# A graph block on one core: the step loop written out, edge keys without a mask, row ends in a table, and a ring of six transposed adjacencies

## The chip, the cores and the metric

The kernel runs on one core of a Trainium2 chip. The metric is device time in microseconds (us), the time of one execution; the number that counts is the median of several runs. The engines go by their short names: PE is the matrix engine (PEld its weight loads), DVE the vector engine, ACT the scalar engine, POOL is GpSimd, SP the engine that issues the transfers here.

## The reference, cut to what matters

There are 64 graphs of 128 nodes with 128 features, and `adj` holds the edge values (zero where there is no edge).

```python
h = relu(layernorm(x))
# first layer, for every graph: a filter for every edge value e = adj[i, j]
g = exp(coeff * (e[:, :, None] - offsets) ** 2)          # 64 offsets
Wf = (softplus(g @ W1.T + b1) - ln2) @ W2.T + b2
Wf = Wf * adj[:, :, None]
y = sum_j (h @ Wa.T)[j] * (Wf * adj[:, :, None])[i, j]
x = x + (softplus(y @ Wd1.T + bd1) - ln2) @ Wd2.T + bd2
# second layer, two steps of the same product
h = relu(layernorm(x))
for _ in range(2):
    h = swish((adj @ h) @ W + b)
x = x + h
```

The kernel does the first layer only for the places of `adj` that are not empty. It lists a graph's edges in up to 1280 slots (10 tiles of 128).

## The kernel before, in words

**Steps.** All engines run the same sequence of steps `b` from -5 to 71, one graph per step in a deep pipeline: in step `b` the edges of graph `b` are listed, the filters of graphs `b-2` and `b-3` are worked out, their messages are summed for `b-3` and `b-4`, and the dense rest of the first layer and the two products of the second follow 5 to 8 steps behind. Work on pairs of graphs is split over an even and an odd step. Each step has ten slots `t`, one per tile. `steps` (the helper that every engine calls) writes out steps -5 to 11, runs steps 12 to 55 as eleven turns of a loop with four steps in each, and writes out steps 56 to 71. Inside the loop the step number lives in a register, so the counts that waits compare with, and the addresses in DRAM, are computed by register instructions on each engine. `Batch` hides the difference. `settle` is one semaphore increment that stands between some waits and the instruction behind them.

**Listing the edges.** The adjacency `adj` of a pair is loaded (SP), transposed on PE and copied to `adjT` by DVE (L654, even steps, t = 4; two buffers). POOL forms `maskN` from the loaded adjacency (L970); a product with a triangular matrix makes of it the running count of edges of each row, `rank` (DVE, L658). Its last column (`deg`, L662) gives through two small products the first and the last slot of each row, `oo` (L672, odd steps, t = 2; two buffers). From `rank`, `oo` and a mask of the non-empty places `maskT` (POOL, L985) DVE forms the key of each place, its slot number or zero (L678, odd steps, t = 5, one instruction for each graph of the pair):

```python
v.scalar_tensor_tensor(parts[q.pp][:, k, 0, :], rank[:, k, :],
                       oo[q.pp][:, 0, k:k + 1], maskT[:, k, :],
                       ALU.add, ALU.mult).then_inc(S["key_d"], 1)
```

Right behind it (t = 6) `most`, the largest row end so far, is brought up to date (L683). It is read once near the end, in `find_flags` (L740), which decides whether a second, general program must run instead; it does not run for this input.

**Expanding.** From the row ends DVE makes `Qend` and `Qbeg` (L603, L606; t = 3), POOL subtracts them in two halves to `Q`, which says for every slot to which row it belongs (L960). PE multiplies `Q` with `parts` (key, high and low part of `adjT`, of `rf`): each slot then has its row's keys, adjacency and features. ACT copies the keys (`Ksb`, L839) and the features (`Gsb`, L842) out of PSUM, DVE picks the slot's own place by comparing the key with the slot number and multiplying by the adjacency (`Wsc`, L584, `list_edges`). PE may expand further tiles only when that is done (`w_d`). All of PE's products go through a helper and have line L381.

**Later uses of the transposed adjacency.** POOL squares it to `adjQ` for the bias (L1025). For the second layer, six and seven steps later, POOL copies it to `adjL` (L1030, odd steps) and from there to `adjM` (L993, even steps); both products of the second layer (`hn_p1`, `hn_p2`) read `adjM`.

**Around them on the queues.** POOL, odd step: parts of `rf`, `rfb`, `Q`, `xb` (L1022), `adjQ`, `adjL`. POOL, even step: `maskN`, the deviations of the two normalizations (L942 to L949), `Q`, `maskT`, parts of `adjT` (L932, L934), `adjM`, `res`. DVE, odd step, in order from t = 3: `Qend`, `Qbeg`, `ds`, `zsig` (L626), `Wsc` and messages, `hs`, the two keys, `most`, `Wsc` and messages. ACT, odd step, from t = 5: `zgate` (L821, waits for `zsig`), `dabs`, `hid`, `dexp`, `ex`, `Ksb`, `Gsb`, `rf` (L894). PE's second-layer product in t = 8 of an odd step needs the PSUM bank that ACT empties with `rf`.

Of the kernel before, what the change touches and what calls it, by code (L numbers as in the profile page):

```python
# [22 lines left out]
P = 128  # L36
# [11 lines left out]

# [7 lines left out]

class Batch:


    def __init__(self, k, c):  # L60
        self.k, self.c = (0, 4 * k + c) if isinstance(k, int) else (k, c)
        self.static = isinstance(k, int)

    def __add__(self, d):
        return Batch(self.k, self.c + d)

    @property
    def n(self):
        return self.c if self.static else 4 * self.k + self.c

    @property
    def pair(self):

        return self.c // 2 if self.static else 2 * self.k + self.c // 2

    @property
    def half(self):

        return self.c // 4 if self.static else self.k + self.c // 4

    @property
    def p4(self):
        return self.c % 4

    @property
    def p2(self):
        return self.c % 2

    @property
    def pp(self):  # L90

        return (self.c // 2) % 2

    def within(self, nb):
        return not self.static or 0 <= self.c < nb


def wait(eng, sem, count):

    if not (isinstance(count, int) and count <= 0):  # L100
        eng.wait_ge(sem, count)


def settle(eng, S):


    eng.sem_inc(S["settled"], 1)


def build(nc, x, adj, packed, rows, slots, out):  # L110
# [4 lines left out]
    with ctx:  # L115
# [6 lines left out]
        def sem(name):  # L122
# [3 lines left out]

# [22 lines left out]

# [12 lines left out]
        adjT = [sb(f"adjT{k}", [P, 2, P]) for k in range(2)]  # L162
# [25 lines left out]

        xpost = [sb(f"xpost{k}", [P, 2, P]) for k in range(2)]
        xb = sb("xb", [P, 2, P])  # L190
        adjL = [sb(f"adjL{k}", [P, 2, P]) for k in range(2)]
        adjM = [sb(f"adjM{k}", [P, 2, P]) for k in range(2)]
# [23 lines left out]

# [3 lines left out]

# [15 lines left out]
            adjTp adjT_d ahi adjS_d maskN_d maskT_d rank_d rank_c deg_d offs_d oo_d key_d most_d  # L236
            Qe_d Qb_d Q_d kx_d w_d et_d erow_d dsq_d gau_d x_d ex_d hid_d gw_d gc_d msg_d y_mm
            yT_d dp ds_d abs_d dexp_d dln_d dsp_d ep xb_d adjL_d adjM_d x2_d bn2_d mv2_d rs2_d nm2_d h2_d
# [6 lines left out]


# [21 lines left out]

# [3 lines left out]
        def last_pair(o):  # L272

            return o.static and o.c == NB - 2
# [12 lines left out]

# [21 lines left out]


        ROUNDS = [slice(0, 3 * P), slice(3 * P, HALF)]
        ROUND_SLOT = [4, 6]


        @block.sync
        def _(sp):
            def load_x(q):

                wait(sp, S["h1_d"], 2 * q.pair - 2)
                settle(sp, S)  # L320
# [3 lines left out]
            def load_adj(q):  # L324
# [3 lines left out]
                settle(sp, S)  # L328
# [3 lines left out]
            def step(b):  # L332
                if b.static and b.c == -5:
                    load_x(Batch(0, 0))
# [3 lines left out]
                if b.static and b.c == -4:  # L338
# [3 lines left out]
                if b.static and b.c == -4:  # L342
                    sp.dma_start(row_bc[:, :], rows.to_broadcast((P, R_ALL))).then_inc(S["row_in"], 16)
                if b.p2 == 1 and (b + -3).within(NB):
                    q = b + -3
                    wait(sp, S["xb_d"], q.pair - 1)
                    settle(sp, S)
# [3 lines left out]
                if m.within(NB):  # L351

                    sp.wait_ge(S["erow_d"], m.n + 1)
                    settle(sp, S)
# [3 lines left out]
                    settle(sp, S)  # L358
                    wait(sp, S["dsq_d"], m.n - 1)
                    settle(sp, S)  # L360
# [6 lines left out]
                if b.p2 == 1 and o.within(NB):  # L367
                    sp.wait_ge(S["res_d"], o.pair + 1)
                    settle(sp, S)
# [6 lines left out]


        @block.tensor
        def _(pe):
# [8 lines left out]
            pe.wait_ge(S["w_cast"], 7)  # L388

            def first_product(e, c):  # L390

                if c == 0:
# [3 lines left out]
                    pe.wait_ge(S["erow_d"], min(rows, NB) if e.static else rows)  # L396
                    pe.wait_ge(S["oo_d"], min(pairs, NB // 2) if e.static else pairs)
# [44 lines left out]
            def rows_and_offsets(b):  # L442
                m, q = b + -1, prep_pair(b)

                wait(pe, S["oo_d"], min(q.pair, NB // 2) if b.static else q.pair)
# [35 lines left out]
            def rest_products(b, t):  # L481
# [15 lines left out]
                if b.p2 == 1 and s.within(NB) and t == 8:  # L497
                    pe.wait_ge(S["st_d"], 2 * d + 1)
                    bank_free(pe, b, "hn2")
                    both(lambda k: mm(psA[:, k, :], hs[1][:, k, :], adjM[s.pp][:, k, :])).then_inc(S["hn_p2"], 1)  # L500
# [11 lines left out]
            def step(b):  # L512
                if b.static and b.c == FLAGS_STEP + 1:
# [3 lines left out]
                for t in range(0, TILES, 2):  # L517
# [4 lines left out]
                    if b.within(NB) or e.within(NB):  # L522
                        read = TILES * b.n + t - 2
                        wait(pe, S["w_d"], min(read, TILES * NB) if b.static else read)
# [21 lines left out]

        @block.vector
        def _(dve):
            v = nc.vector
            v.memset(most[:, :], 0.0).then_inc(S["w_cast"], 1)  # L550
# [11 lines left out]
            dve.wait_ge(S["w_cast"], 7)  # L562

            def moments(c, xt, bn, mv, s_bn, s_mv, stage):
# [5 lines left out]
                if stage == 1:  # L570
                    dve.wait_ge(s_bn, 2 * c + 2)
                    settle(dve, S)
# [23 lines left out]
            def column_bounds(m, t):  # L596

                if t == 3:
                    if m.static and m.c == 0:
# [3 lines left out]
                    v.tensor_scalar(Qend[:, :], iota[:, :], oo[m.pp][:, 1, m.p2:m.p2 + 1], None, ALU.is_gt)\  # L603
                     .then_inc(S["Qe_d"], 1)
                if t == 3:
                    v.tensor_scalar(Qbeg[:, :], iota[:, :], oo[m.pp][:, 0, m.p2:m.p2 + 1], None, ALU.is_gt)\  # L606
# [26 lines left out]
            def prep_vectors(b, t):  # L633
# [13 lines left out]
                if b.p2 == 0:  # L647
                    if t == 4:
                        dve.wait_ge(S["adjTp"], c + 1)
                        wait(dve, S["adjL_d"], c - 1)  # L650
                        wait(dve, S["adjS_d"], c - 1)
                        wait(dve, S["adjQ_d"], c - 1)
                        wait(dve, S["maskT_d"], c - 1)
                        v.tensor_copy(adjT[q.pp][:, :, :], psA).then_inc(S["adjT_d"], 1)  # L654
# [8 lines left out]
                else:  # L663
                    if t == 2:
# [3 lines left out]
                        wait(dve, S["key_d"], 2 * c - 2)  # L668
                        wait(dve, S["Qb_d"], 2 * c - 2)
                        wait(dve, S["Qe_d"], 2 * c - 2)  # L670
                        wait(dve, S["most_d"], c - 1)
# [641 lines left out]
```

## Time and profile before

| what | value |
|---|---|
| runs | 847.63, 847.87, 848.08 us; median 847.87 us |
| profiled execution | span 847.2 us from its first to its last instruction (no other time of it is given) |
| PE busy | 776.8 us, 92% |
| DVE, ACT busy | 702.2 us (83%), 691.4 us (82%) |
| POOL busy | 546.8 us (65%) |
| TensorE clock | mean granted 0.979 of full speed |
| transfers | 39.87 MB, mean 47 GB/s |

How to read it: the profile is one execution by the hardware profiler. Times are us from the first instruction unless marked ns. Register, branch and semaphore instructions are not counted as busy. A matmul's end is modelled, so a busy PE need not be at its peak.

### The profile page before, as it was taken

What the parts mean: (1) busy time and instruction counts of PE and PEld (TensorE: products, weight loads), DVE (VectorE), ACT (ScalarE), POOL (GpSimd) and SP (SyncE); (2) the same over time, 40 slices, a digit from 0 to 9 for tenths busy, and PEclk for the clock granted to TensorE, in tenths of its full rate; (3) what the DMA queues carried; (4) which work ended last, traced back from release to release, by engine and by line L of the source; (5) the groups of instructions that cost most, each with busy time, mean ns of one, the idle gap of its engine ahead of it and who ended that gap; (6) DMA issues with size and microseconds to landing.
All of it is one profiled execution on the core that took longest, in us unless ns stands there. A gap on an engine that the chain in (4) does not pass through costs nothing. (4 is left out here: it accounts for less than half of the span.)

```text
span 847.2 us, 24819 instructions
## 1 busy us (share of the span) xinstructions
PE 776.8 (92%) x5638; PEld 671.6 (79%) x5638; DVE 702.2 (83%) x2898; ACT 691.4 (82%) x1697; POOL 546.8 (65%) x803
## 2 busy tenths in 40 slices
PE   2799999999999999999999999999999999999972
PEld 1578888888888888888888888888888888888762
DVE  3768888898888889888888988888898888888652
ACT  2577889888888988889898888989888898888853
POOL 4756766766686676668767666876766687665210
PEclk9889999999999999999999999999999999999995
DMA  3111110111111011111101211110111111101100
GB/s 102 30 51 51 52 56 27 57 59 44 47 56 56 25 53 56 46 45 56 56 27 52 56 47 44 56 56 28 51 56 48 43 57 52 43 27 45 51 7 12
DMA packets 46814, 39.87 MB, mean 47 GB/s; under 512 B 4784, under 2 KB 38192, under 8 KB 46768
## 3 DMA queue, kind: packets, MB, share of 16 engines
q1 hardware_dynamic: 46768, 39.35, 15.7%
q8 instruction: 18, 0.29, 0.1%
q14 instruction: 28, 0.23, 0.1%
HBM read 34.81 MB, written 4.52 MB: 46 GB/s over the span
## 5 line engine op out<-in xcount | busy, mean ns | idle before, releaser
L381 PE MATMUL psT<-parts,Q 128*128 128x384 f32 (+1 forms) x1280 | 271.1, 335 | 12.3 <-DVE Wsc L584 5.7
L584 DVE SCALAR_TENSOR_TENSOR Wsc<-Ksb,cst,psT 128x128 f32<-128x128 f32 x640 | 196.1, 344 | 71.9 <-ACT Gsb L842 69.2
L960 POOL TENSOR_TENSOR Q<-Qbeg,Qend 128x640 fp32r<-128x640 f16 x128 | 182.3, 1445 | 58.1 <-DVE Qbeg L606 32.1
L381 PEld LDWEIGHTS psT<-wT,hid 128*128 128x128 f32 x1280 | 168.5, 190 | 57.0 <-issue 56.1
L381 PEld LDWEIGHTS psT<-parts,Q 128*128 128x128 f32 x1280 | 194.6, 193 | 21.6 <-issue 14.0
L381 PE MATMUL psT<-wT,hid 128*128 128x128 f32 x1280 | 208.1, 285 | 1.1 <-DVE msg L592 0.7
L381 PE MATMUL psY<-Wsc,msg 128*128 128x128 f32 x1280 | 196.7, 276 | 0.0
L592 DVE SCALAR_TENSOR_TENSOR msg<-psT,eT,Gsb 128x128 f32<-128x128 f32 x640 | 193.8, 344 | 1.6 <-PE psT L381 1.2
L381 PEld LDWEIGHTS psY<-Wsc,msg 128*128 128x128 f32 x1280 | 170.9, 192 | 1.6
L942 POOL TENSOR_SCALAR tt<-mv 128x2 f32<-128x2 f32 x64 | 25.5, 398 | 193.7 <-DVE mv L574 191.4
L839 ACT ACTIVATE Ksb<-psT 128x256 f32<-128x256 f32 x320 | 122.5, 383 | 16.5 <-PE psT L381 14.0
L842 ACT ACTIVATE Gsb<-psT 128x256 f32<-128x256 f32 x320 | 124.6, 389 | 0.0
L788 ACT ACTIVATE ex<-psX,cst 128x768 f32<-128x768 f32 (+1 forms) x128 | 101.1, 790 | 12.1 <-PE psX L381 10.3
L792 ACT ACTIVATE hid<-ex,half_c 128x768 f32<-128x768 f32 (+1 forms) x128 | 106.4, 831 | 0.1
L381 PE MATMUL psX<-gau,wT 64*128 64x384 f32 (+1 forms) x512 | 104.8, 487 | 0.7 <-DVE msg L592 0.7
L381 PE MATMUL psM<-adjM,hs 128*128 128x128 f32 x256 | 42.9, 292 | 31.8 <-ACT rf L894 23.2
L381 PEld LDWEIGHTS psM<-adjM,hs 128*128 128x128 f32 x256 | 34.8, 197 | 37.3 <-issue 31.2
L381 PEld LDWEIGHTS psX<-gau,wT 64*128 64x128 f32 x512 | 39.0, 186 | 25.5 <-issue 23.0
L821 ACT ACTIVATE zgate<-zsig 128x256 f32<-128x256 f32 x64 | 27.2, 426 | 35.8 <-DVE zsig L626 35.8
L918 ACT ACTIVATE dsq<-eb,cst 128x640 f32<-128x640 f32 x64 | 55.0, 860 | 0.6 <-DMA eb<-edge_values 0.6
L812 ACT ACTIVATE zabs<-zs 128x256 f32<-128x256 f32 x64 | 26.4, 412 | 35.5 <-DVE zs L622 35.5
L626 DVE SCALAR_TENSOR_TENSOR zsig<-zs,zln 128x256 f32<-128x256 f32 x64 | 49.6, 775 | 6.3 <-ACT zln L817 6.3
(96 smaller groups left out, 1351.9 us busy)
## 6 DMA issues: line engine op xcount, KB each, us to landing
eb<-edge_values SPq DMA_DIRECT2D x128, 160.0 KB, 3.1
xin<-in_x SPq DMA_DIRECT2D x32, 128.0 KB, 2.4
adjin<-in_adj SPq DMA_DIRECT2D x32, 128.0 KB, 2.7
xpost<-in_x SPq DMA_DIRECT2D x32, 128.0 KB, 2.7
out<-res SPq DMA_DIRECT2D x32, 128.0 KB, 2.6
edge_values<-erow SPq DMA_DIRECT2D x64, 5.0 KB
cst<-in_packed SPq DMA_DIRECT2D x1, 582.5 KB, 4.2
iota<-in_slots SPq DMA_DIRECT2D x1, 320.0 KB, 5.7
```

The lines of the kernel that those rows point to most:

```text
L381: return nc.tensor.matmul(o, a, b, start=start, stop=stop)
L584: v.scalar_tensor_tensor(Wsc[b.p4][:, t * P:(t + 1) * P], Ksb[:, (b.p2 + c) % 2, t % 2, :], tcol[:, t:t + 1], psT[:, bank(b, t), 1, :], AL ...
L592: v.scalar_tensor_tensor(msg[:, u % 5, :], psT[:, bank(b, t), 3, :], eT[e.p4][:, u:u + 1], Gsb[e.p4][:, u * P:(u + 1) * P], ALU.mult, ALU. ...
L626: v.scalar_tensor_tensor(zsig[:, :, :], zs[:, :, :], 0.0, zln[:, :, :], ALU.min, ALU.subtract)\
L788: a(exp_at, psX[:, :, 0:part.stop - part.start], ACT.Exp, bias=b1c).then_inc(S["ex_d"], 1)
L792: a(hid_at, exp_at, ACT.Ln, bias=half_c[:, :], scale=0.5).then_inc(S["hid_d"], 1)
L812: a(zabs[:, :, :], zs[:, :, :], ACT.Abs).then_inc(S["zabs_d"], 1)
L821: a(zgate[:, :, :], zsig[:, :, :], ACT.Exp).then_inc(S["zgate_d"], 1)
L839: a(Ksb[:, (b.p2 + h) % 2], psT[:, k:k + 2, 0, :], ACT.Copy)
L842: a(Gsb[b.p4][:, (t - 1) * P:(t + 1) * P].rearrange("p (k n) -> p k n", k=2), psT[:, k:k + 2, 2, :], ACT.Copy).then_inc(S["gc_d"], 1)
L918: a(dsq[:, :], eb[m.p2][:, :], ACT.Square, bias=neg_off).then_inc(S["dsq_d"], 1)
L960: g.tensor_tensor(Q[m.p2][:, part], Qbeg[:, part], Qend[:, part], ALU.subtract)\
```

## The change

The loop is written out: all 77 steps stand in the program, no engine keeps a step number in a register, and `Batch` holds a plain number. The `settle` increments of the main program go (the general program keeps its own). The mask `maskT` goes: a key is now the row's running count plus its first slot for empty places too, where the adjacency by which `Wsc` is multiplied is zero. `oo` becomes one table for all pairs, so it waits for no reader; `most` goes, and `find_flags` takes the largest of the table's 64 row ends at once. `adjT` has six buffers; both second-layer products read them, and the copies `adjL` and `adjM` go. The copy to `adjT` now waits for the second-layer products of six pairs before.

```diff
+RING = 6
 class Batch:
-    def __init__(self, k, c):
-        self.k, self.c = (0, 4 * k + c) if isinstance(k, int) else (k, c)
-        self.static = isinstance(k, int)
+    def __init__(self, n):
+        self.n = n
...
-        adjT = [sb(f"adjT{k}", [P, 2, P]) for k in range(2)]
+        adjT = [sb(f"adjT{k}", [P, 2, P]) for k in range(RING)]
-        maskT = sb("maskT", [P, 2, P], BF16)
-        oo = [sb(f"oo{k}", [P, 2, 2]) for k in range(2)]
-        most = sb("most", [P, 2])
+        oo = sb("oo", [P, 2, NB // 2, 2])
-        adjL = [sb(f"adjL{k}", [P, 2, P]) for k in range(2)]
-        adjM = [sb(f"adjM{k}", [P, 2, P]) for k in range(2)]
...
         def steps(eng, step):
-            for n in range(-5, 12):
-                step(Batch(0, n))
-            with eng.Fori(3, NB // 4 - 2) as k:
-                for c in range(4):
-                    step(Batch(k, c))
-            for n in range(NB - 8, NB + 8):
-                step(Batch(0, n))
+            for n in range(-5, NB + 8):
+                step(Batch(n))
...
-                    pe.wait_ge(S["adjM_d"], d + 1)
+                    pe.wait_ge(S["adjT_d"], d + 1)
-                    both(lambda k: mm(psA[:, k, :], hs[0][:, k, :], adjM[s.pp][:, k, :])).then_inc(S["hn_p1"], 1)
+                    both(lambda k: mm(psA[:, k, :], hs[0][:, k, :], adjT[s.pair % RING][:, k, :])).then_inc(S["hn_p1"], 1)
...
-                        wait(dve, S["adjL_d"], c - 1)
-                        wait(dve, S["adjS_d"], c - 1)
-                        wait(dve, S["adjQ_d"], c - 1)
-                        wait(dve, S["maskT_d"], c - 1)
-                        v.tensor_copy(adjT[q.pp][:, :, :], psA).then_inc(S["adjT_d"], 1)
+                        wait(dve, S["hn_p2"], c - RING + 1)
+                        wait(dve, S["adjS_d"], c - RING + 1)
+                        wait(dve, S["adjQ_d"], c - RING + 1)
+                        v.tensor_copy(adjT[c % RING][:, :, :], psA).then_inc(S["adjT_d"], 1)
...
-                        dve.wait_ge(S["maskT_d"], c + 1)
                         wait(dve, S["kx_d"], 2 * TILES * (c - 1))
                         for k in range(2):
-                            v.scalar_tensor_tensor(parts[q.pp][:, k, 0, :], rank[:, k, :],
-                                                   oo[q.pp][:, 0, k:k + 1], maskT[:, k, :],
-                                                   ALU.add, ALU.mult).then_inc(S["key_d"], 1)
-                    if t == 6:
-                        wait(dve, S["most_d"], c)
-                        v.tensor_tensor(most[:, :], most[:, :], oo[q.pp][:, 1, :], ALU.max)\
-                         .then_inc(S["most_d"], 1)
+                            v.tensor_scalar(parts[q.pp][:, k, 0, :], rank[:, k, :], oo[:, 0, c, k:k + 1], None,
+                                            ALU.add).then_inc(S["key_d"], 1)
...
-                v.tensor_tensor(bound[:, 3:4], most[:, 0:1], most[:, 1:2], ALU.max).then_inc(S["bound_d"], 1)
+                v.tensor_reduce(bound[:, 3:4], oo[:, 1, :, :].rearrange("p c k -> p (c k)"), AX.X, ALU.max)\
+                 .then_inc(S["bound_d"], 1)
...
-                    g.tensor_scalar(maskT[:, :, :], aT, 0.0, 0.0, ALU.is_equal, ALU.is_equal).then_inc(S["maskT_d"], 1)
...
-                    g.tensor_copy(adjM[r.pp][:, :, :], adjL[r.pp][:, :, :]).then_inc(S["adjM_d"], 1)
...
-                    g.tensor_copy(adjL[r.pp][:, :, :], adjT[r.pp][:, :, :]).then_inc(S["adjL_d"], 1)
```

## Rows read from the trace of the kernel before

**Rows 1.** First part of the page: engines' busy us, share of the span, instructions.
```profile
PE 776.8 (92%) x5638; PEld 671.6 (79%) x5638; DVE 702.2 (83%) x2898; ACT 691.4 (82%) x1697; POOL 546.8 (65%) x803
```

**Rows 2.** Windows: length, busy PE, PEld, DVE, ACT, POOL (instructions); PE clock, DMA, GB/s.
```profile
120.82:145.02 24.20, 23.40 (x178) 20.55 (x177) 21.59 (x93) 21.36 (x54) 16.96 (x25) 1.00 0.18 52
638.48:663.53 25.05, 24.09 (x178) 20.79 (x177) 21.40 (x91) 21.46 (x54) 17.57 (x27) 1.00 0.17 48
712.17:736.38 24.21, 23.43 (x179) 20.56 (x178) 21.59 (x93) 21.36 (x55) 17.27 (x26) 1.00 0.16 45
145.02:712.17 567.15, 545.52 (x4050) 475.49 (x4049) 499.07 (x2073) 492.86 (x1220) 396.91 (x576) 1.00 0.16 49
```

**Rows 3.** Waits of the whole span: what waited, for what: us in total, times, longest.
```profile
PE psM L381 <- ACT rf L894: 23.2, 27, 1.0
```

**Rows 4.** Timeline of a written-out odd step: start, us, what, idle before it.
```profile
715.55 2.95 POOL L960 TENSOR_TENSOR Q<-Qbeg,Qend 128x640 fp32r<-128x640 f16 x2 [1.44 <-DVE Qend L603]
...
716.08 1.16 DVE L626 SCALAR_TENSOR_TENSOR zsig<-zs,zln 128x256 f32<-128x256 f32 x1
...
717.27 0.42 ACT L821 ACTIVATE zgate<-zsig 128x256 f32<-128x256 f32 x1 [1.18 <-DVE zsig L626]
...
720.13 0.39 ACT L894 ACTIVATE rf<-psM 128x256 f32<-128x256 f32 x1
...
720.66 0.68 PE L381 MATMUL psM<-adjM,hs 128*128 128x128 f32 x4 [0.78 <-ACT rf L894]
...
722.10 0.35 DVE L584 SCALAR_TENSOR_TENSOR Wsc<-Ksb,cst,psT 128x128 f32<-128x128 f32 x1 [0.35 <-ACT Gsb L842]
```

**Rows 5.** Groups by line: count, busy us, mean ns; idle before.
```profile
L985 POOL TENSOR_SCALAR maskT<-adjT 128x256 bf16<-128x256 f32 x32 | 41.2, 1288 | 2.7 <-DVE adjT L654 2.7
L678 DVE SCALAR_TENSOR_TENSOR parts<-rank,oo,maskT 128x128 fp32r<-128x128 f16 x64 | 37.1, 618 | 0.0
L683 DVE TENSOR_TENSOR most<-most,oo 128x2 f32<-128x2 f32 x32 | 18.5, 579 | 0.0
L1030 POOL COPY adjL<-adjT 128x256 f32<-128x256 f32 x32 | 12.6, 395 | 0.0
```

**Rows 6.** Timeline of the first steps: DVE, POOL, PE.
```profile
18.11 0.68 DVE L606 TENSOR_SCALAR Qbeg<-iota,oo 128x1280 f16<-128x1280 f16 x1
...
19.34 2.84 POOL L960 TENSOR_TENSOR Q<-Qbeg,Qend 128x640 fp32r<-128x640 f16 x2
...
21.02 2.47 PE L381 MATMUL psT<-parts,Q 128*128 128x384 f32 x8 [1.74 <-DVE parts L678]
...
33.70 2.80 POOL L960 TENSOR_TENSOR Q<-Qbeg,Qend 128x640 fp32r<-128x640 f16 x2 [0.95 <-DVE Qend L603]
...
34.02 2.63 DVE L678 SCALAR_TENSOR_TENSOR parts<-rank,oo,maskT 128x128 fp32r<-128x128 f16 x2
36.58 0.56 DVE L683 TENSOR_TENSOR most<-most,oo 128x2 f32<-128x2 f32 x1
...
37.82 2.47 PE L381 MATMUL psT<-parts,Q 128*128 128x384 f32 x8 [2.81 <-DVE Wsc L584]
...
58.54 0.35 DVE L683 TENSOR_TENSOR most<-most,oo 128x2 f32<-128x2 f32 x1
...
60.09 0.83 PE L381 MATMUL psT<-parts,Q 128*128 128x384 f32 x4 [0.79 <-DVE msg L592]
...
82.05 0.82 PE L381 MATMUL psT<-parts,Q 128*128 128x384 f32 x4 [0.27 <-DVE msg L592]
```

**Rows 7.** Timeline, the same stretch: a small cast beside POOL's Q, and ACT's copy.
```profile
25.93 2.77 POOL L960 TENSOR_TENSOR Q<-Qbeg,Qend 128x640 fp32r<-128x640 f16 x2
...
28.06 0.66 DVE L662 CAST deg<-rank 128x2 bf16<-128x2 f16 x1
...
35.33 0.38 ACT L842 ACTIVATE Gsb<-psT 128x256 f32<-128x256 f32 x1
```

**Rows 8.** DMA queues in 120.82 to 145.02 us: packets, MB, share of 16 engines.
```profile
q8 instruction: 2, 0.03, 0.6%
```

More of the change, by code:

```diff
@@ L332, in step @@
             def step(b):
-                if b.static and b.c == -5:
-                    load_x(Batch(0, 0))
+                if b.n == -5:
+                    load_x(Batch(0))
                     sp.dma_start(cst[:, :], packed).then_inc(S["w_in"], 16)
@@ L337, in step @@
                     load_adj(b + 4)
-                if b.static and b.c == -4:
+                if b.n == -4:
                     sp.dma_start(iota[:, :], slots.to_broadcast((P, T))).then_inc(S["iota_in"], 16)
@@ L394, in first_product @@
                     rows, pairs = e.n + 2, e.pair + 2 + e.p2
-                    pe.wait_ge(S["erow_d"], min(rows, NB) if e.static else rows)
-                    pe.wait_ge(S["oo_d"], min(pairs, NB // 2) if e.static else pairs)
+                    pe.wait_ge(S["erow_d"], min(rows, NB))
+                    pe.wait_ge(S["oo_d"], min(pairs, NB // 2))
                 wait(pe, S["ex_d"], 2 * e.n + c)
@@ L443, in rows_and_offsets @@
                 m, q = b + -1, prep_pair(b)
-                wait(pe, S["oo_d"], min(q.pair, NB // 2) if b.static else q.pair)
+                wait(pe, S["oo_d"], min(q.pair, NB // 2))
                 if m.within(NB):
@@ L499, in rest_products @@
                     bank_free(pe, b, "hn2")
-                    both(lambda k: mm(psA[:, k, :], hs[1][:, k, :], adjM[s.pp][:, k, :])).then_inc(S["hn_p2"], 1)
+                    both(lambda k: mm(psA[:, k, :], hs[1][:, k, :], adjT[s.pair % RING][:, k, :])).then_inc(S["hn_p2"], 1)
                 s, d = b + -Z2_STEP, (b + -Z2_STEP).pair
@@ L512, in step @@
             def step(b):
-                if b.static and b.c == FLAGS_STEP + 1:
+                if b.n == FLAGS_STEP + 1:
                     pe.wait_ge(S["flags_d"], 1)
@@ L523, in step @@
                         read = TILES * b.n + t - 2
-                        wait(pe, S["w_d"], min(read, TILES * NB) if b.static else read)
+                        wait(pe, S["w_d"], min(read, TILES * NB))
                     if e.within(NB):
@@ L598, in column_bounds @@
                 if t == 3:
-                    if m.static and m.c == 0:
+                    if m.n == 0:
                         dve.wait_ge(S["iota_in"], 16)
@@ L981, in even_step @@
                     pool.wait_ge(S["adjT_d"], c + 1)
-                    aT = adjT[q.pp][:, :, :]
-                    wait(pool, S["key_d"], 2 * c)
-                    settle(pool, S)
-                    g.tensor_scalar(maskT[:, :, :], aT, 0.0, 0.0, ALU.is_equal, ALU.is_equal).then_inc(S["maskT_d"], 1)
+                    aT = adjT[c % RING][:, :, :]
                     split(parts[q.pp][:, :, 1, :], parts[q.pp][:, :, 3, :], aT, S["ahi"], S["adjS_d"], c,
                           lambda: wait(pool, S["kx_d"], 2 * TILES * (c - 1)))
-                r = b + -4
-                if r.within(NB):
-                    pool.wait_ge(S["adjL_d"], r.pair + 1)
-                    wait(pool, S["hn_p2"], r.pair - 1)
-                    settle(pool, S)
-                    g.tensor_copy(adjM[r.pp][:, :, :], adjL[r.pp][:, :, :]).then_inc(S["adjM_d"], 1)
                 o = b + -Z2_STEP
@@ L1024, in odd_step @@
                 if r.within(NB):
-                    g.tensor_tensor(adjQ[r.pp][:, :, :], adjT[r.pp][:, :, :], adjT[r.pp][:, :, :], ALU.mult)\
+                    g.tensor_tensor(adjQ[r.pp][:, :, :], adjT[c % RING][:, :, :], adjT[c % RING][:, :, :], ALU.mult)\
                      .then_inc(S["adjQ_d"], 1)
-                    wait(pool, S["adjM_d"], c - 1)
-                    settle(pool, S)
-                    g.tensor_copy(adjL[r.pp][:, :, :], adjT[r.pp][:, :, :]).then_inc(S["adjL_d"], 1)
             def step(b):
```

63 lines of the change are left out of this document (22 added, 41 removed).

## The prediction

> **What bounds the kernel now.** I first read the shares of busy time [rows 1]: PE 92%, DVE and ACT 83 and 82%, POOL 65%. An average doesn't say who sets the pace, so I cut the span by windows at the same product of every second step, the squared adjacency in slot 2 of an odd step, which stands at 120.82, 145.02, 712.17 and 736.38 us. Each window of [rows 2] but the last is one pair of steps, that is two graphs. The reader is to see three things there. In a pair that is written out already, PE is busy for 23.40 of 24.20 us, and the pairs at 120.82 and 712.17 us take 24.20 and 24.21 us, 590 us apart. All these pairs have the clock at 1.00, the level of 2.4 GHz, so the clock tells none of them apart. And the stretch from 145.02 to 712.17 us, which holds the loop, takes 567.15 us for 23 pairs, 24.66 us each; the pair at 638.48 us, in which a turn of the loop ends, takes 25.05 us. The work is the same; what differs is that counts come from registers and that there is a branch back.
>
> PE's own idle time in a pair is some 0.8 us. The waits show nearly all of it in one place: the second-layer product of odd steps waits for ACT's copy `rf`, 23.2 us in 27 waits [rows 3]. The timeline of a written-out odd step tells why [rows 4]: DVE's `zsig` stands beside POOL's `Q` and takes 1.16 us; ACT's `zgate` waits 1.18 us for it; ACT then works through its queue without a break up to `rf`, and PE has stood for 0.78 us. The keys and `most` come behind `zsig` on DVE, and are in none of these links.
>
> **The loop written out.** It covers steps 12 to 55; the 46 steps, 23 pairs, from 145.02 to 712.17 us have its entry and exit in them: 567.15 us [rows 2]. Written out, 23 pairs by the 24.20 us of [rows 2] are 556.6 us. **Term: -10.5 us.** Bounds: an optimist lets it cost no more than PE's busy 23.40 us a pair (another -18.4 us, which would need the wait for `rf` gone too); a pessimist keeps all the loop's time (0). I take the straight pairs, because they are the same code with the same work at both ends of the loop, and agree to 0.01 us. The written-out pairs still hold the `settle` increments; they are beside DVE's, POOL's and SP's work, none of which PE waits for in these pairs but through `zsig`, and I give their removal nothing. Their cover is the idle time of POOL ahead of `Q` (1.44 us) and DVE's wait for `Gsb` (0.35 us) [rows 4]; since they are removed, losing that cover could only add a gain.
>
> **The instructions removed in a steady pair.** On POOL a mask of 1.29 us and two copies (0.40 us for `adjL`, taken for `adjM` too) go, 2.1 us for each pair [rows 5]. POOL stood idle for 1.44 us ahead of `Q`, until DVE's row ends came [rows 4]: it will stand longer, and `Q` starts when it did. **Term: 0.** On DVE `most` (0.58 us) goes and two keys (0.62 us each) become another operation [rows 5]. DVE waits 0.35 us for `Gsb` shortly behind them [rows 4], and PE's wait ahead of that is for `rf`. **Term: 0** in the steady state, whatever the new key costs down to nothing, and up to about 0.3 us more than before; behind that point `Wsc` would be late, and PE's next expansion with it. The ring: the two products read the same 128 by 128 operand from another buffer, and their new wait is for a copy made eight steps earlier (`the copy `adjM` was ready two steps ahead); PE gains or loses nothing. The new wait of DVE's copy to `adjT` (even step, slot 4) is for the second product of the pair six back, which PE issued in slot 8 three steps earlier, some 30 us; with fewer buffers `adjT`, and behind it `rank`, `deg` and messages on DVE's queue, would wait for PE. On SP waits lose an increment each and addresses no longer come from registers; SP's transfers aren't moved in its queue.
>
> **The first steps.** Here DVE is late, and PE waits for it. In step 1 the two keys take 2.63 us beside POOL's `Q` (from 33.70 us, 2.80 us), `most` 0.56 us more, and PE stands for 2.81 us [rows 6]. How long does the new key take there? It isn't in the trace. Bounds: it may be held by POOL exactly as the old one (no gain), or run freely in well under 0.3 us, so that the next `Wsc` starts when `Gsb` is there, at 35.33 + 0.38 = 35.71 us [rows 7], against 36.58 + 0.56, about 37.1 us [rows 6]: 1.4 us. The nearest row is another operation with one SBUF source: the cast of `deg`, two elements wide, takes 0.66 us from 28.06 us, to 28.72 us, while `Q` runs from 25.93 to 28.70 us [rows 7]. It ended when `Q` ended. So I take the key as held, and only `most` as gained: 0.5 us in step 1. In step 3 `most` leaves 0.3 us earlier (its 0.35 us overlaps its neighbour) of a wait of 0.79 us, in step 5 the whole wait of 0.27 us goes [rows 6]. At the start PE's first expansion waits 1.74 us for the keys, and these go with `Q` at 19.34 us [rows 6]; the mask ahead of that on POOL (1.29 us on the mean [rows 5]) is gone, but `Q` then waits for DVE's row ends, ready at 18.11 + 0.68 = 18.79 us [rows 6]. That bounds the gain by 0.55 us; I take half of it, 0.3 us, since DVE and POOL meet there too. **Term: 0.5 + 0.3 + 0.3 + 0.3, -1.4 us, between 0 and -2.7 us** (with free keys 1.4 in step 1, the whole 0.79 and 0.27 us in steps 3 and 5, and 0.3 at the start). What is late next in steps 1 and 3 is still `Wsc`, behind the keys.
>
> A rule bears on that choice. The Trainium skill, page "SBUF — State Buffer", section "Who interferes with whom", says that a `tensor_scalar` can run in a mode that needs the port pair shared with GpSimd, and that whoever comes second is then blocked for the whole instruction. By it the mask's removal buys the keys no freedom; the cast's row agrees. Were the key outside that mode, the page would let it run beside `Q`, and the sum would be that of the free keys.
>
> **The end.** `find_flags` reduces 64 row ends rather than comparing two columns; its wait is over long before. **Term: under +0.1 us.**
>
> **Sum.** -10.5 - 1.4 + 0.1 = -11.8 us. The profiled execution's span is 847.2 us, so the span comes to 835.4 us. The median of the runs, 847.87 us, stands 0.7 us above the span, and the same work lies around it afterwards: **836.1 us**.
>
> **Rivals.**
>
> *Free keys.* The new key doesn't touch what POOL holds. Then the first steps give 2.7 us: 847.87 - 10.5 - 2.7 + 0.1 = 834.8 us. Against it stands the cast's row; for it, that 16-bit numbers become 32-bit ones here, which no row shows. 20%.
>
> *The wait for `rf` closes.* If `zsig` no longer stood beside `Q`, the 23.2 us of [rows 3] would go too: about 813 us. Both are still released by the same DVE instructions in the same slot, and nothing between them is taken away. 4%.
>
> *The gain isn't there.* PE's pairs may be paced by something that the loop only hides, or the change does away with less than the register work, so that the time stays within 2 us of 847.9 us. The straight pairs speak against it; they differ from the new ones only in having the extra POOL and DVE work. 4%.
>
> *Slower: instructions arrive late.* The loop's code stays put, whereas 44 written-out steps must be brought in from memory. In one straight pair one instruction queue moved 2 packets, at 0.6% of 16 engines by 24.2 us: 2.3 us, about 1.2 us each [rows 8]. At 1.5 packets a pair (an estimate: some pairs have one) the 23 pairs have about 34. If each stopped its engine for its whole length, that is 41 us: 877 us. It decides from 0.35 us a packet, where the 11.8 us are used up. Against it: that very pair took 24.20 us [rows 2], so nothing stopped for its packets. 4%.
>
> **How the numbers follow.** The forecast has 68%, free keys 20%, and the other three 4% each. Forecast and free keys, with half a microsecond for the straight pairs and the bounds of the first steps, reach from 833.5 to 838.5 us; I let it end at 839.0 us, for a part of the loop's cost that stays on other engines. A measurement of this kernel tells about 0.2% (1.7 us) from no change. Faster by more: forecast, free keys and the closing wait, 92%; within: 4%; slower: 4%.
>
> **What would show it.** In the profile afterwards pairs of 24.2 us all the way, PE busy near 93%, the wait for `rf` still there 27 times or so and 0.8 us long, `zsig` still over 1 us in odd steps, POOL's share lower by some 65 us with its idle time ahead of `Q` longer, keys of about half a microsecond in steady steps and over 1 us each beside `Q` in steps 1 and 3, and instruction packets over the whole span. The prediction is wrong if pairs in the middle are not those of the ends, if PE waits show instruction fetch or `Wsc` in steady steps, or if the first graph's messages aren't 1 to 3 us earlier.

## The result and the profile after

The changed kernel takes **832.62 us** (median of four runs, 831.43 to 833.60) against 847.88 us on the same chip: ratio 0.9822, 95% interval 0.9808 to 0.9836, 15.3 us faster. The forecast was 836.1 us with a range from 833.5 us; the sign and the main term held, the gain was 3.5 us more than forecast, and the median lies 0.9 us below the range. The profiled execution took 832.27 us at a span of 830.4 us.

The first line of the page, against [rows 1]: PE is at 92% as before, of a shorter span. DVE has lost 30 us and POOL 65 us of work.

```profile
PE 766.2 (92%) x5638; PEld 666.4 (80%) x5638; DVE 672.6 (81%) x2865; ACT 687.9 (83%) x1697; POOL 481.3 (58%) x707
```

The windows of the changed kernel, cut at the same product as [rows 2] (first a pair in the steps that were straight already, then the 23 pairs of the former loop, then the first steps on both sides of step 3):

```profile
117.33:141.47 24.14, 23.34 (x179) 20.51 (x177) 21.09 (x92) 21.33 (x55) 15.00 (x23) 1.00 0.18 51
141.47:696.86 555.39, 537.03 (x4050) 471.98 (x4049) 477.53 (x2050) 490.21 (x1220) 348.95 (x507) 1.00 0.17 51
...
20.45:49.14 28.69, 23.26 (x112) 18.26 (x112) 19.02 (x88) 18.18 (x49) 20.93 (x28) 0.88 0.13 38
...
49.14:141.47 92.33, 90.09 (x677) 78.58 (x675) 78.35 (x339) 77.37 (x189) 55.22 (x80) 1.00 0.17 49
```

The former loop now runs at 555.39 / 23 = 24.15 us a pair, as the pair before it, 24.14 us. It was 567.15 us: 11.8 us are gone there. PE is busy for 23.34 of the 24.14 us, so 0.8 us of idle time is left in each pair, where it was.

The waits of the whole span say where: the wait for `rf` of [rows 3] has stayed, with the same count. POOL's wait for the row ends, ahead of `Q`, is far longer (105.9 us for `Qend` and `Qbeg` together, 55.5 us before) and no wait of PE in these pairs follows from it: it is where POOL's removed work was.

```profile
POOL Q L882 <- DVE Qend L540: 104.9, 35, 5.9
...
PE psM L321 <- ACT rf L819: 21.7, 27, 0.9
```

The timeline of one odd step after the loop's old end, to be laid beside [rows 4]. Again `zsig` stands beside `Q` (1.16 us), `zgate` waits 1.19 us for it, and PE waits 0.80 us for `rf`. The chain is unchanged link by link; only POOL came to `Q` earlier and stood for 3.37 us, not 1.44:

```profile
700.23 2.94 POOL L882 TENSOR_TENSOR Q<-Qbeg,Qend 128x640 fp32r<-128x640 f16 x2 [3.37 <-DVE Qend L540]
700.75 1.16 DVE L563 SCALAR_TENSOR_TENSOR zsig<-zs,zln 128x256 f32<-128x256 f32 x1
701.95 0.42 ACT L746 ACTIVATE zgate<-zsig 128x256 f32<-128x256 f32 x1 [1.19 <-DVE zsig L563]
...
703.38 0.90 DVE L609 TENSOR_SCALAR parts<-rank,oo 128x128 fp32r<-128x128 f16 x2
...
704.81 0.39 ACT L819 ACTIVATE rf<-psM 128x256 f32<-128x256 f32 x1
704.96 0.35 DVE L521 SCALAR_TENSOR_TENSOR Wsc<-Ksb,cst,psT 128x128 f32<-128x128 f32 x1 [0.68 <-ACT Gsb L767]
...
705.34 0.68 PE L321 MATMUL psM<-adjT,hs 128*128 128x128 f32 x4 [0.80 <-ACT rf L819]
```

DVE's removed work shows in the line at 704.96 us: the first `Wsc` behind the keys now waits 0.68 us for ACT's `Gsb`. In the step of [rows 4] of the kernel before, the first `Wsc` behind `most` came 0.08 us after it; the wait of 0.35 us at 722.10 us, which the prediction took for DVE's cover, is that of the next tile:

```profile
719.64 0.56 DVE L683 TENSOR_TENSOR most<-most,oo 128x2 f32<-128x2 f32 x1
720.28 0.35 DVE L584 SCALAR_TENSOR_TENSOR Wsc<-Ksb,cst,psT 128x128 f32<-128x128 f32 x1
```

The first steps, to be laid beside [rows 6]. In step 0 the keys start ahead of `Q` and run unheld, 0.47 us for two; PE waits 1.05 us, now for `Q`, where it waited 1.74 us for the keys. In step 1 the keys meet `Q` and are held with it: 2.51 us for the two, against 2.63 us of the old ones. PE's stall behind them is 2.21 us, against 2.81. In step 3 0.38 us of 0.79 us are left, and the 0.27 us of step 5 are gone:

```profile
18.67 0.47 DVE L609 TENSOR_SCALAR parts<-rank,oo 128x128 fp32r<-128x128 f16 x2
18.89 2.86 POOL L882 TENSOR_TENSOR Q<-Qbeg,Qend 128x640 fp32r<-128x640 f16 x2 [0.96 <-DVE Qbeg L543]
...
20.45 2.50 PE L321 MATMUL psT<-parts,Q 128*128 128x384 f32 x8 [1.05 <-POOL Q L882]
...
31.56 0.55 DVE L540 TENSOR_SCALAR Qend<-iota,oo 128x1280 f16<-128x1280 f16 x1
...
32.70 2.75 POOL L882 TENSOR_TENSOR Q<-Qbeg,Qend 128x640 fp32r<-128x640 f16 x2 [1.56 <-DVE Qend L540]
...
33.02 2.51 DVE L609 TENSOR_SCALAR parts<-rank,oo 128x128 fp32r<-128x128 f16 x2
...
33.16 0.85 PE L321 MATMUL psT<-parts,Q 128*128 128x384 f32 x4 [0.17 <-DVE Wsc L521]
...
36.22 1.85 PE L321 MATMUL psT<-parts,Q 128*128 128x384 f32 x8 [2.21 <-DVE Wsc L521]
...
57.12 0.82 PE L321 MATMUL psT<-parts,Q 128*128 128x384 f32 x4 [0.38 <-DVE msg L529]
```

Instructions now come in over the whole span; these are the DMA queues that bring them. 116 packets in 830 us, and no wait of PE in the profile answers to them:

```profile
q8 instruction: 48, 0.79, 0.4%
q14 instruction: 68, 0.56, 0.2%
```

### The profile page after: what moved, and what is told of

Same layout as the page of the kernel before. It is cut to its first block, busy times and chain, and to the rows that moved or that the text cites. A ratio compares the mean times of both kernels' runs of the same rounds, so it can differ in the third digit from the quotient of the medians.

```text
span 830.4 us, 21170 instructions
## 1 busy us (share of the span) xinstructions
PE 766.2 (92%) x5638; PEld 666.4 (80%) x5638; DVE 672.6 (81%) x2865; ACT 687.9 (83%) x1697; POOL 481.3 (58%) x707
## 4 chain that ended last, share of the span: by engine, by line
PE 77%; ACT 8%; issue 7%; DVE 7%; DMA 1%; ACTq 0%; POOL 0%; SPq 0%; DVEq 0%; POOLq 0%
PE psT L321 36%; PE psY L321 16%; PE psM L321 12%; PE psX L321 10%; DVE zsig L563 4%; ACT dabs L723 1%; ACT rf L819 1%; ACT dexp L726 1%; ACT Ksb L764 1%; PE psM L414 1%; PE psM L403 1%; PE psX L390 1%; DVE Wsc L521 1%; DMA cst<-in_packed 1%; ACT Gsb L767 1%
## 5 line engine op out<-in xcount | busy, mean ns | idle before, releaser
L864 POOL TENSOR_SCALAR tt<-mv 128x2 f32<-128x2 f32 x64 | 20.7, 323 | 191.5 <-DVE mv L511 189.1
L321 PE MATMUL psM<-adjT,hs 128*128 128x128 f32 x256 | 42.4, 289 | 30.1 <-ACT rf L819 21.7
L321 PEld LDWEIGHTS psM<-adjT,hs 128*128 128x128 f32 x256 | 34.4, 195 | 35.6 <-issue 29.6
L563 DVE SCALAR_TENSOR_TENSOR zsig<-zs,zln 128x256 f32<-128x256 f32 x64 | 47.8, 747 | 6.3 <-ACT zln L742 6.3
```

What stands on the lines that cost most here:

```text
L321: return nc.tensor.matmul(o, a, b, start=start, stop=stop)
L563: v.scalar_tensor_tensor(zsig[:, :, :], zs[:, :, :], 0.0, zln[:, :, :], ALU.min, ALU.subtract)\
```

## The experiments

Theory A is the prediction's: the gain is the loop's own cost, and PE's wait for `rf` covers what else was removed. The marks used below are the first products with the squared adjacency in steps 3, 11 and 57: in the changed kernel 49.14, 141.47 and 696.86 us.

**The kernel before, once more.** A second profile, for its own time beside its span.

> The kernel before once more, for a second profile of it. Theory A (the first profile of before is typical): span near 847.2 us, 1.8 us less than its own time, and the stretch from the last sum product to the end 34.3 us as before. Theory B (the first profile was a long execution by about 1 us, since the profiled execution of the changed kernel lies 1.87 us above its span and the median of before only 0.7 us): span near 846.0 us at a time of 847.9 us, with the stretch after the last sum product about 1 us shorter.

848.6 us at a span of 846.7 us; the former loop 567.18 us. So 1.9 us lie around the span, as in the changed kernel. The earlier profiled execution (span 847.2 us) was then itself about 849 us, over its median; the prediction's 0.7 us mixed the two. The same work lies around both spans, so it moved no term.

**The loop alone, written out.**

```diff
-            for n in range(-5, 12):
-                step(Batch(0, n))
-            with eng.Fori(3, NB // 4 - 2) as k:
...
+            for n in range(-5, NB + 8):
+                step(Batch(0, n))
```

> Only the loop is written out; masks, copies, the running maximum and the settle increments stay. Theory A (the loop's register work and branch cost what the straight pairs showed): 847.9 - 10.5 = 837.4 us, 836.8 to 838.0, steady pairs of 24.20 us, first steps as in the kernel before. Theory B (a larger part of the 15.3 us comes from straight code, for instance a settled phase that the short straight stretches never reached): under 835.5 us, steady pairs of 24.14 us. Late instructions: over 840 us.

837.99 us against 848.06 (ratio 0.9883, interval 0.9865 to 0.9902): **-10.1 us**. Its windows, for the first steps and for the former loop:

```profile
20.71:50.73 30.02, 22.62 (x111) 17.57 (x112) 21.49 (x92) 18.22 (x49) 23.47 (x31) 0.89 0.14 37
...
50.73:144.03 93.30, 90.39 (x677) 78.72 (x676) 80.34 (x343) 77.46 (x189) 61.66 (x89) 1.00 0.16 49
...
144.03:701.09 557.06, 538.28 (x4051) 472.86 (x4050) 495.22 (x2073) 490.83 (x1220) 395.38 (x576) 1.00 0.17 51
```

The 23 pairs take 557.06 us, 24.22 each: the forecast of 556.6 us came from straight pairs of the kernel before, and was right to 0.5 us. In the kernel before the two pairs of one turn took 24.34 us (from 614.14 us) and 25.05 us (from 638.48 us), so most of the loop's cost stands in the pair with the branch back. Of the 10.1 us, 2.9 us were PE's idle time and 7.2 us its modelled busy time ([rows 2]: 545.52 us; here 538.28 us); which of the register instructions or branches hold PE up is not shown.

From here to the changed kernel another 5.4 us go, and the windows of both place them: 557.06 - 555.39 = 1.7 us in the former loop, 93.30 - 92.33 = 1.0 us in steps 3 to 11, 30.02 - 28.69 = 1.3 us between the first expansion and step 3 (at granted clocks of 0.89 and 0.88, so the clock doesn't tell the two apart). Up to the first expansion it is 0.7 us, counted from the first `maskN` (10.91 us in the written-out kernel, 10.21 us in the changed one), as that waits for its load and starts at 9.80 and 10.24 us.

**The parts put back into the changed kernel, one at a time.** First `most`; its result is read by nothing there, so it is work and nothing else.

```diff
+                    if t == 6:
+                        wait(dve, S["most_d"], c)
+                        v.tensor_tensor(most[:, :], oo[:, 1, max(c - 1, 0), :], oo[:, 1, c, :], ALU.max)\
+                         .then_inc(S["most_d"], 1)
```

> The changed kernel with one small maximum put back in slot 6 of every odd step on DVE, where the running maximum stood (it takes two neighbouring columns of the table; nothing reads it). Theory A (what is left of the steady 0.06 us a pair, after mask, settle and copies each made 0.01 us or less, and most of the gain of step 1, is this instruction): pairs at 24.18 to 24.20 us, the first sum product (49.1 us) 0.5 us or more later, 834 to 835 us. Rival (the 0.06 us comes from the waits that the table and the ring took off DVE's queue): pairs at 24.15 us, 833 us.

835.83 us (ratio to before 0.9865, interval 0.9849 to 0.9882), 3.2 us over the changed kernel. The former loop takes 556.53 us, 1.1 us more, and steps 3 to 11 0.75 us more:

```profile
141.78:698.31 556.53, 537.46 (x4051) 472.55 (x4049) 492.37 (x2073) 489.85 (x1221) 352.01 (x507) 1.00 0.17 51
...
48.70:141.78 93.08, 90.33 (x676) 78.73 (x675) 79.62 (x343) 77.33 (x189) 55.54 (x80) 1.00 0.17 49
```

So an instruction of half a microsecond costs 1.1 / 23 = 0.05 us a pair in the mean: covered for nine tenths, and not wholly. It isn't spread evenly: 10 of the 23 pairs take 24.13 or 24.14 us, as without `most`, 11 take 24.20 to 24.22 us, and two 24.40 and 24.42 us (one pair of the changed kernel, too, takes 24.32 us). The cover lies on DVE's own queue. With `most` back, DVE's wait for `Gsb` behind it falls from 0.68 to 0.17 us, and is not used up:

```profile
706.40 0.35 DVE L522 SCALAR_TENSOR_TENSOR Wsc<-Ksb,cst,psT 128x128 f32<-128x128 f32 x1 [0.17 <-ACT Gsb L772]
```

In step 1 its timeline has PE's stall behind the keys at 2.72 us, 0.51 more than without `most`, which is the 0.5 us that the forecast gave it there:

```profile
35.01 0.58 DVE L614 TENSOR_TENSOR most<-oo 128x2 f32<-128x2 f32 x1
...
36.27 1.13 PE L322 MATMUL psT<-parts,Q 128*128 128x384 f32 x4 [2.72 <-DVE Wsc L522]
```

The rest of the 3.2 us stands up to step 3 and in the last 33 us. There the granted clock falls to half (the level of 1.2 GHz) for part of the time, and two profiles of the kernel before differ by 0.4 and 0.5 us. From the first expansion to step 3 this kernel takes 28.77 us at a granted clock of 0.94; the kernel with the `settle` increments, below, takes 28.17 us at the same clock, so some 0.6 us belong to `most`.

Then the mask, with the masked keys:

```diff
+                        dve.wait_ge(S["maskT_d"], c + 1)
...
-                            v.tensor_scalar(parts[q.pp][:, k, 0, :], rank[:, k, :], oo[:, 0, c, k:k + 1], None,
-                                            ALU.add).then_inc(S["key_d"], 1)
+                            v.scalar_tensor_tensor(parts[q.pp][:, k, 0, :], rank[:, k, :],
+                                                   oo[:, 0, c, k:k + 1], maskT[:, k, :],
+                                                   ALU.add, ALU.mult).then_inc(S["key_d"], 1)
...
+                    g.tensor_scalar(maskT[:, :, :], aT, 0.0, 0.0, ALU.is_equal, ALU.is_equal).then_inc(S["maskT_d"], 1)
```

> The changed kernel with the mask put back on POOL and the two keys multiplied by it. Theory A (the first expansion and the pairs of the first steps come from the mask and the maximum, the steady pairs hardly): first expansion 0.5 us or more later, pairs 24.14 to 24.16 us, 833.2 us. Rival (the keys and the mask make the 0.06 us a pair): pairs back to 24.20 us, 834.5 to 835.5 us.

834.03 us (0.9842, interval 0.9826 to 0.9859): 1.4 us over the changed kernel, about what its runs scatter. The trace places it: from the first `maskN` to the first expansion it takes 10.81 us (10.21 in the changed kernel, 10.90 before), in the former loop 0.01 us a pair. And in the timeline of step 1 POOL comes to `rfb` later, `Qend` stands beside it (0.78 us for 0.55), and PE's next expansion waits 0.39 us, not 0.17:

```profile
32.20 0.73 POOL L931 TENSOR_TENSOR rfb<-rf,row_bc 128x256 f32<-128x256 f32 x1
32.51 0.78 DVE L541 TENSOR_SCALAR Qend<-iota,oo 128x1280 f16<-128x1280 f16 x1
...
34.33 0.85 PE L322 MATMUL psT<-parts,Q 128*128 128x384 f32 x4 [0.39 <-DVE Wsc L522]
```

Then the increments (`settle` at its old places on SP, DVE and POOL), and in another kernel the two copies (`adjL`, `adjM`, the second-layer products reading `adjM`):

> The changed kernel with the settle increments put back on SP, DVE and POOL. Theory A (they lie beside other work): pairs stay at 24.14 us, 832.6 us within the scatter. Rival (the increment on DVE ahead of the second moments delays DVE and with it PE): pairs at 24.16 to 24.20 us, 833.5 to 834.5 us.

833.09 us (0.9830, interval 0.9814 to 0.9846).

> The changed kernel with POOL's two copies of the transposed adjacency put back and read by the products of the second layer, the ring for the rest. Theory A (POOL has idle time ahead of Q, nothing waits for it): pairs stay at 24.14 us, 832.6 us within the scatter. Rival (POOL's later maskN or its port meets DVE's instructions behind it): pairs at 24.17 to 24.20 us, 833.5 to 834.5 us.

832.79 us (0.9824, interval 0.9807 to 0.9840). Neither can be told from the changed kernel; the former loop takes 555.82 and 555.57 us, under 0.02 us a pair more. The four single costs, 3.2 + 1.4 + 0.5 + 0.2 = 5.3 us, add up to the 5.4 us between the written-out kernel and the changed one. The runs of each of these kernels scatter by 1.4 to 2.2 us, so that the sum comes out so closely is in part luck. The table of row ends and the ring were not put back alone.

**The mask taken out of the kernel before, with its loop.** The keys change as in the diff; `maskT` and its waits go.

```diff
-                        wait(dve, S["maskT_d"], c - 1)
...
-                        dve.wait_ge(S["maskT_d"], c + 1)
...
-                    g.tensor_scalar(maskT[:, :, :], aT, 0.0, 0.0, ALU.is_equal, ALU.is_equal).then_inc(S["maskT_d"], 1)
```

> The loop stays; only the mask and its multiplication go (key by tensor_scalar, the POOL mask instruction gone). Theory A (in step 1 the key is held by POOL's Q as before, but the start comes earlier because Q starts earlier): -0.5 to -1.2 us, 846.7 to 847.4 us, steady pairs unchanged at 24.34 and 25.05 us. Rival (the lighter DVE and POOL shorten every pair): 0.06 us or more per pair, over 2 us in all together with the start, 845.8 us or less.

**899.17 us** (ratio 1.0602, interval 1.0583 to 1.0620), 51 us slower with less work. No theory had that. The trace shows one gap of DVE behind each branch back, some 5 us long and released by nothing that the profile shows (the waits, then DVE and PE of its timeline):

```profile
DVE x L703 <- issue: 48.8, 10, 5.2
```

```profile
257.78 0.34 DVE L592 SCALAR_TENSOR_TENSOR msg<-psT,eT,Gsb 128x128 f32<-128x128 f32 x1
263.08 0.42 DVE L703 TENSOR_TENSOR x<-psM,xb 128x256 f32<-128x256 f32 x1 [4.96 <-issue]
...
263.66 0.68 PE L381 MATMUL psM<-cst,hnT 128*128 128x128 f32 x4 [3.51 <-DVE x L703]
```

And its DMA queues between 200 and 740 us, which holds ten branches back; the kernel before, in its loop from 200 to 690 us, has no instruction packet at all:

```profile
q14 instruction: 50, 0.41, 0.3%
```

That is 50 packets, five a turn. Behind each stall the granted clock is at half (the level of 1.2 GHz) for 3.4 us, once for 6.8 us, so part of the 51 us may be clock. The theory formed from it: DVE's loop, two instructions shorter in each turn (337 for 339, counted in the traces from one branch to the next), has come to lie so that its instructions are fetched anew at every branch back.

**The same, with DVE's program at its old length.** Two waits that are satisfied already stand where the two for `maskT` stood.

```diff
-                        wait(dve, S["maskT_d"], c - 1)
+                        wait(dve, S["adjS_d"], c - 1)
...
-                        dve.wait_ge(S["maskT_d"], c + 1)
+                        dve.wait_ge(S["adjT_d"], c + 1)
```

> The loop kernel without the mask, as in the run that came out at 899 us, but with two waits put on DVE's queue again (on semaphores that stand already), so that DVE's program has its old length of instructions. Theory A (in that run DVE's loop lay so in memory that each turn had to bring its code in anew, 5.7 us a turn; the mask itself has no part in it): instruction packets in the middle of the span gone, 846.5 us, 845.5 to 847.8. Rival (the missing mask itself hurts the loop, by order on DVE or POOL): 890 us or more again.

846.36 us (0.9988, interval 0.9978 to 0.9997): the instruction packets and the stall are gone, and the mask's removal is worth 1.3 us in the old loop, where it was 1.4 us in the straight kernel. The 5.7 us a turn of the expectation were 5.2: from one branch to the next a turn takes 54.6 us in the mean with the stall, and 49.4 without.

**The wait for `rf`, taken away.** `zsig` moves one slot up in the changed kernel, ahead of the row ends that release `Q`.

```diff
-            SILU1_SLOT, SILU2_SLOT = [0, 4, 5], [2, 4, 8]
+            SILU1_SLOT, SILU2_SLOT = [0, 3, 5], [2, 4, 8]
```

> The changed kernel with zsig of odd steps issued in slot 3, ahead of Qend and Qbeg, so that POOL's Q does not yet run beside it. Theory A (PE's one wait in a steady pair comes from zsig held beside Q, through ACT): zsig falls from 1.16 to 0.42 us, ACT's wait of 1.2 us goes, the wait for rf (21.7 us in 27 waits) goes for the most part: 832.6 - 15 to - 21, 812 to 818 us. Rival (ACT is full on its own and rf comes late anyway): the wait for rf stays above 0.5 us, gain under 5 us, 828 us or more. Second rival (zsig now waits for zln, and with it Qend, Qbeg and Q come late): PE waits for Q, slower than 832.6 us.

**809.40 us** (ratio to before 0.9546, interval 0.9531 to 0.9560), faster than both kernels and than was expected. A pair takes 23.35 us, and PE is busy for 23.34 of it; the 23 pairs of the former loop take 537.38 us, 18.0 us less than in the changed kernel. The second fence has the group of `zsig` in 200 to 600 us, 423 ns each where the changed kernel has a mean of 747 over the span. The third has the two keys: they have come beside `Q` and take 1.84 us, not 0.90, and `Wsc` behind them waits for nothing:

```profile
139.57:676.95 537.38, 536.87 (x4050) 471.59 (x4049) 482.83 (x2050) 493.20 (x1221) 349.71 (x507) 1.00 0.17 53
580.01:603.36 23.35, 23.34 (x178) 20.51 (x178) 21.16 (x90) 21.45 (x55) 15.15 (x23) 1.00 0.18 53
```

```profile
L563 DVE SCALAR_TENSOR_TENSOR zsig<-zs,zln 128x256 f32<-128x256 f32 x35 | 14.8, 423 | 2.5
```

```profile
308.82 1.84 DVE L609 TENSOR_SCALAR parts<-rank,oo 128x128 fp32r<-128x128 f16 x2
310.58 0.33 DVE L521 SCALAR_TENSOR_TENSOR Wsc<-Ksb,cst,psT 128x128 f32<-128x128 f32 x1
```

**The same slot in the kernel before.** The same edit, with the loop, the mask and `most`.

> The kernel before with its loop, masks and copies, and only zsig of odd steps moved to slot 3. Theory A (the wait for rf is one gap of its own, in the loop as in straight code): the 23.2 us of that wait go, 847.9 - 21 to - 24, 824 to 827 us, loop pairs about 23.5 and 24.2 us. Rival (in the loop the register work on ACT and DVE takes the place of that gap): 830 us or more.

832.21 us (0.9819, interval 0.9802 to 0.9835): 15.5 us, where the changed kernel gained 23.2. The wait for `rf` is gone, and another has come (waits of the whole span); even the straight pairs take 23.86 us, not 23.35:

```profile
PE psT L381 <- DVE msg L592: 16.2, 33, 0.9
```

**What stands behind the new wait.** The changed kernel with `zsig` moved up, and once `most`, once the mask put back, by the edits above.

> The changed kernel with the sigmoid of the first stage moved up one slot (as in the run that gave 809.4 us) and with the maximum of neighbouring table rows back on VectorE. Theory A: with that wait gone nothing covers VectorE's work beside GpSimd's Q, so the 0.56 us instruction delays messages and costs 0.1 to 0.4 us a pair in the steady state: 813 to 822 us, and TensorE's busy share of a pair falls under its 23.34 of 23.35 us. Rival: it stays covered, as nearly in the changed kernel (0.05 us a pair): 810 to 812.5 us, pairs of 23.35 to 23.42.

822.65 us (0.9703, interval 0.9685 to 0.9720), so `most` costs 13.2 us there, and 3.2 us where PE waits for `rf`. The 23 pairs take 546.38 us, 23.76 each and 0.39 more than without it, about the length of the instruction. The waits, and one odd step of the timeline:

```profile
PE psT L322 <- DVE msg L530: 13.3, 32, 1.0
```

```profile
314.51 1.84 DVE L610 TENSOR_SCALAR parts<-rank,oo 128x128 fp32r<-128x128 f16 x2
...
316.27 0.43 DVE L614 TENSOR_TENSOR most<-oo 128x2 f32<-128x2 f32 x1
316.62 0.33 DVE L522 SCALAR_TENSOR_TENSOR Wsc<-Ksb,cst,psT 128x128 f32<-128x128 f32 x1
...
317.90 0.81 PE L322 MATMUL psT<-parts,Q 128*128 128x384 f32 x4 [0.42 <-DVE msg L530]
```

The keys lie beside `Q`, `most` behind them moves `Wsc` and the messages, and PE's next expansion comes 0.42 us late. Two waits went when `zsig` moved: PE's for `rf`, and DVE's for `Gsb` behind the keys. It is DVE's that `most` had used up in part before (0.68 to 0.17 us); the two were not taken away apart.

> The changed kernel with the sigmoid of the first stage moved up one slot and with GpSimd's mask and the masked keys back. Theory A: the mask lengthens GpSimd's turn by 1.3 us and the keys' form on VectorE is nearly the same, so the cost stays small: GpSimd's Q comes no later than the tables it waits for; 809.5 to 812 us, pairs of 23.35 to 23.45. Rival: keys held until the mask is there delay the transposed adjacency: pairs of 23.6 or more, 815 us or more.

814.22 us (0.9606, interval 0.9588 to 0.9623), 4.8 us more than without the mask, pairs of 23.47 us: between what the theory and the rival gave. The 23 pairs (140.48 to 680.60 us) take 540.12 us, with PE busy for 537.09: its 3.0 us of idle time are 23 waits of 0.13 us, one a pair, and all of them stand ahead of the same expansion as with `most`. The two masked keys take 1.95 us beside `Q` there, 0.11 more than the new ones, and DVE again has no wait behind them. The two costs, 0.39 and 0.12 us, make up the 0.51 us between the straight pairs of the kernel before with `zsig` moved (23.86 us) and those of the changed kernel with `zsig` moved (23.35 us).

## Why the prediction was right, and where it was wrong

Two terms were too small: DVE's removed work in the steady pairs (nothing forecast, 1.9 us measured) and the first steps (1.4 us forecast, 3.0 us measured). Together that is 3.5 us, as much as the gain was larger than forecast.

- **The loop, -10.5 us:** right. Alone it gave 10.1 us, and the pairs came out as those that were straight already. The pace of a loop that has straight copies of its own body at both ends can be read from them.
- **The wait for `rf` stays:** right, 27 waits of 0.8 us, and so were `zsig`'s stay beside `Q`, POOL's longer idle time and PE's 92% (93% was named). The bound that the text gave up for it (another 18.4 us) was real: the slot alone gives 23.2 us, 18.0 of them in the 23 pairs.
- **DVE's removed work in steady pairs, "Term: 0":** this step failed, by 1.7 us over 23 pairs and 0.2 us in the pairs behind them. The text argued that PE waits for `rf` ahead of that point and that DVE waits 0.35 us for `Gsb` behind it. The 0.35 us were read at another `Wsc`, that of the next tile; the first one behind the keys came 0.08 us behind `most`. So DVE had hardly any room there, and removing `most` and shortening the keys gave it 0.6 us of it. `most` alone costs 0.05 us a pair in the mean; with `zsig` moved up, where DVE has no wait left behind the keys, it costs 0.39 us. The mask, the copies and the increments were each under 0.02 us a pair, as said. By which link the 0.05 us reach PE is open: with `most` back `Wsc` still waits for `Gsb`, so it isn't that `Wsc` comes late there; PE's modelled busy time differs by 0.4 us over the 23 pairs, and its wait for `rf` makes up the rest (19.1 us against 18.4).
- **The first steps, -1.4 us:** right in its mechanism, short in size. At equal granted clock, the written-out kernel and the changed one differ by 0.7 us up to the first expansion (forecast 0.3), by 1.3 us from there to step 3 (0.5) and by 1.0 us from step 3 to 11 (0.6): 3.0 us, beyond the 2.7 us of the bound. That bound counted 0.3 us up to the first expansion, although the text had just named 0.55 us as the most there, and it took the keys to end with `Q`; they came ahead of `Q`, unheld, and the wait became one for `Q`. In step 1 the stall behind the keys shrank by 0.6 us as forecast, but the text priced that one wait alone: with the mask off POOL's queue, `rfb` no longer fell beside `Qend` (0.55 us against 0.98), and the expansion ahead of the stall waited 0.17 us against 0.59; with the mask put back both returned in part.
- **The held keys:** right. In step 1 they were held beside `Q` in the new form as well, 2.51 us for two that take 0.47 us unheld (in step 3 they took 1.90 us, not over 1 us each as was named). So the rival of free keys, whose 834.8 us lies nearer to the result, was wrong in its mechanism. The rule of the Trainium skill that the forecast named (page "SBUF — State Buffer", section "Who interferes with whom") agrees with these two rows.
- **The sum:** 10.1 + 3.0 + 1.7 + 0.2 (the 4.5 pairs behind step 57) = 15.0 us; the medians differ by 15.3 us. The forecast had 11.8 us, and its range ended 0.9 us above the median, since the steady pairs had no bound of their own below zero. The range was wider than its own terms: free keys less half a microsecond are 834.3 us, and the forecast with nothing gained in the first steps and half a microsecond more is 838.0 us.
- **The other rivals:** 116 instruction packets cost nothing that the profile shows; the gain was there; the wait for `rf` stayed.

## What to carry to other kernels

An instruction off the path costs as much as its cover lets through. Here the same half microsecond on the vector engine cost 3.2 us in all where that engine had 0.68 us to wait behind it, and 13.2 us where it had none and PE no longer waited for `rf`. So read the cover at the first instruction behind the work that is to go, and bound the part that gets through. Removals and the wait belong together: one slot moved up brought 23.2 us after the removals, and 15.5 us without them. Read the first steps by every wait on the way, not by the longest alone.

## What the runs showed of the hardware that was not expected

A loop's code can be fetched again in every turn or not at all, by a difference of two instructions. With 339 DVE instructions a turn, no instruction packet moved between 200 and 690 us; with 337 there were five packets a turn and a DVE stall of 4.9 us in the mean of ten, and the kernel was 51 us slower; with two satisfied waits added the time went back to 846.4 us. Straight code of all 77 steps was fetched throughout, and the profile shows no stall for it. The Trainium skill, page "Runtime: NRT & Kernel Launch", section "Instruction fetch mechanics", says that a taken branch to a target outside the pages that are resident makes the engine wait for a fetch, while straight code is fetched ahead; these runs agree. That it is the place of the code in its pages which the two instructions moved, and not its length, was not tried.

The granted clock answered to these stalls. In the one shown above PE stood for 3.51 us and then worked again; from 263 to 268 us the mean granted clock was 0.66, and such a stretch at half clock followed each of the ten stalls. Behind PE's waits of 0.8 us for `rf` it stayed at 1.00.
